# A gated cross-attention and top-1 expert layer: loops written out, attention in groups of eight tiles, outputs stored from the sync queue

## The chip, the cores and the metric

The kernel runs on one core of one Trainium2 chip. The metric is the device time of one execution in microseconds. Below, the engines have the names that the profile uses: PE is TensorE (PEld its weight loads), DVE VectorE, ACT ScalarE, POOL GpSimd, SP SyncE; SPq and ACTq are DMA issues on the queues of SP and ACT.

## The reference

With B = 4 batches of T = 1024 queries and 1024 keys, width 512, 16 heads of 32:

```python
q = layernorm(x) @ W_q;  k, v = split(ctx @ W_kv)
attn = softmax((q k^T + position_bias) * sqrt(32))          # per batch and head
x = x + tanh(g_xattn) * ((attn v) @ W_proj)
z = layernorm(x)
e = argmax(mean_t(z) @ Wr + br)                             # one expert of 8 per batch
x = x + tanh(g_ffn) * (relu(z @ W1[e] + b1[e]) @ W2[e] + b2[e])
```

## The kernel before

Each engine has its own written-out program; semaphores tie them together. There is no planner: the order in each program is the order of the code.

**Stage 1, projections of q, k, v** (0 to 302 us). Eight pieces of 512 tokens. Operands are split into a high and a low part, and each product is three matmuls (hi hi, hi lo, lo hi; line 967, in the first piece also 990). q, k and v go to DRAM (`q_scr`, `k_scr`, `v_scr`). The last piece already computes the scores of four attention tiles between its products.

**Stage 2, attention** (302 to some 1313 us). A tile is 128 queries of one head and batch against 1024 keys: 8 tiles a batch, 32 a head, 512 in all. Eight tiles are called a group below; a head has four, the kernel 64. For each tile:

- PE makes the scores, two matmuls of 128x512 into a pair of the banks 0 to 3 (line 979).
- DVE adds the bias and takes the row minimum in one instruction (line 784), writing `xs`, which holds 8 tiles.
- ACT takes the exponential in place, with the row sum (line 547).
- POOL inverts the sums of two tiles (line 450) and scales both (line 454).
- PE transposes the tile in eight 128x128 pieces, two halves of four (line 1049), into three rotating banks 4 to 6. DVE copies each tile's first half to `probsT` (line 844), ACT its second (line 513, `copy_half`).
- When a batch's eight tiles are copied, PE multiplies them with `v_sb` (line 1060, PV): 8 keys' tiles, 8 matmul instructions each in the profile, in four bursts of two keys' tiles (`KEYS_AT`). ACT copies the sum to `y_stage` and issues four DMAs of 32 KB to `y_scr` (line 623).

The transposes run `LAG = 4` tiles behind the scores. The order on PE is scores(n), perhaps a PV burst, both transposed halves of n - 4; on DVE add_bias(n), copy of n - 4; on ACT exponential(n), copy of n - 4. SP loads `pack` (q and k of a head and batch), `v_sb` and `bias_sb` (8 tiles of 512 KB a head, each used for the four batches) for the next head, each as its buffer comes free.

**Stage 3, output projection, layer norm, routing** (to some 1427 us). Eight pieces of 512 tokens: y is loaded, split by ACT and POOL (`y_hl`, lines 513 and 468), multiplied (line 1099), added to x on DVE (line 904), normalised by POOL (line 486, `z2`) and transposed (line 1126). POOL's y_hl of piece t+2 follows its z2 of piece t. The expert of batch 0 is known after piece 3, and SP then loads its first weights.

**Stage 4, experts** (to the end). 8 pieces by 16 chunks of the hidden width: `hidden` (line 1163) and `result` (line 1178), 12 matmuls each. DVE splits the weights (lines 874, 876). The last piece's `z2_transposes` stand inside the first chunks, and the last batch's routing follows.

Loops over heads and batches run the first and last time as code of their own and the middle as a hardware loop (`repeat`), so register arithmetic stands before many waits.

## Time and profile before

| | us |
|---|---|
| median of 3 runs (2124.44 to 2128.12) | 2126.48 |
| the profiled execution | 2127.87 |
| its span, first to last instruction | 2126.0 |
| PE busy | 2075.3 (98%) |
| DVE busy | 1494.5 (70%) |
| ACT busy | 1188.5 (56%) |
| POOL busy | 928.9 (44%) |

Times in the rows are counted from the start of the span. Matmuls overlap: a row's duration is from its start to a modelled end, so the distance from start to start tells the rate. In the chain of waits each piece is the time that the piece adds to the chain. "x8" is a number of hardware instructions; one PV instruction of the program stands as two in the profile.

### The profile page before, as it was taken

The numbers are of one execution on the slowest core, as the hardware profiler recorded it, in microseconds if no ns is written. First come the engines' busy times: TensorE is split into PE (matmuls) and PEld (weight loads), VectorE is DVE, ScalarE is ACT, GpSimd is POOL, SyncE is SP. The second block draws the span as 40 slices with busy tenths as digits, with TensorE's granted clock in tenths as the row PEclk, the third lists the DMA queues.
The fourth block names the chain that finished last, engine by engine and source line by source line (L and its number), as shares of the span: only waits on it lengthen the run. The fifth ranks groups of instructions, "written<-read, shape, count | busy, mean of one in ns | idle before, by whom it ended". The sixth has DMA issues, their size and how long they took to land.

```text
span 2126.0 us, 42535 instructions
## 1 busy us (share of the span) xinstructions
PE 2075.3 (98%) x14112; PEld 1604.6 (75%) x14112; DVE 1494.5 (70%) x2312; ACT 1188.5 (56%) x2083; POOL 928.9 (44%) x894
## 2 busy tenths in 40 slices
PE   8998999999999999999999999989999999999999
PEld 7886876776777776767767766878888888888887
DVE  6443459999999999999999995455546645566454
ACT  3222258988888898888889884322222222222222
POOL 1111227777777777777777775760101101011010
PEclk9999999999999999999999999989999999999999
DMA  8576366645554654555565434983434434335341
GB/s 294 201 254 244 133 221 183 173 123 133 152 164 144 178 162 118 139 158 155 156 175 156 116 95 155 315 305 101 159 97 156 145 113 163 115 132 163 100 129 60
DMA packets 163388, 341.88 MB, mean 161 GB/s; under 512 B 19442, under 2 KB 52210, under 8 KB 161266
## 3 DMA queue, kind: packets, MB, share of 16 engines
q1 hardware_dynamic: 115714, 265.39, 41.4%
q10 hardware_dynamic: 47600, 75.52, 10.0%
q8 instruction: 45, 0.74, 0.1%
q14 instruction: 29, 0.24, 0.0%
HBM read 265.34 MB, written 75.50 MB: 160 GB/s over the span
## 4 chain that ended last, share of the span: by engine, by line
PE 92%; issue 3%; DVE 2%; DMA 1%; ACT 1%; POOL 1%; ACTq 0%; DVEq 0%; SPq 0%; POOLq 0%
PE bank L1049 23%; PE bank L1178 16%; PE bank L1163 16%; PE bank L1060 12%; PE bank L979 11%; PE bank L967 9%; PE bank L1099 4%; DMA q_scr<-qk_out 1%; PE bank L1126 1%; POOL z L486 1%; PE bank L1014 1%; PE bank L990 1%; ACT probsT L513 0%; DVE xs L784 0%; DVE qk_out L774 0%
## 5 line engine op out<-in xcount | busy, mean ns | idle before, releaser
L784 DVE CUSTOM_DVE_ANT_0 xs<-bank,bias_sb 128x1024 f32<-128x1024 f32 x512 | 624.3, 1219 | 73.3 <-PE bank L979 73.3
L547 ACT ACTIVATE xs<-xs,exp_bias 128x1024 f32<-128x1024 f32 x512 | 588.7, 1150 | 110.8 <-DVE exp_bias L784 108.3
L454 POOL TENSOR_SCALAR xs<-xs,inv_sum 128x1024 f32<-128x1024 f32 x512 | 569.2, 1125 | 41.4 <-POOL inv_sum L450 38.3
L1049 PEld LDWEIGHTS bank<-ident,xs 128*128 128x128 f32 x4096 | 458.7, 141 | 163.5 <-POOL xs L454 85.6
L1049 PE MATMUL bank<-ident,xs 128*128 128x128 f32 x4096 | 547.3, 276 | 19.7 <-ACT probsT L513 14.7
L708 ACT ACTIVATE h_full<-bank,b_sb 128x512 f32<-128x512 f32 x128 | 88.2, 689 | 516.5 <-PE bank L1163 508.9
L979 PE MATMUL bank<-pack 128*128 128x512 f32 x1024 | 364.1, 437 | 2.4 <-DVE qk_out L774 2.4
L844 DVE COPY probsT<-bank 128x512 f32<-128x512 f32 x512 | 351.3, 686 | 19.0 <-PE bank L1049 19.0
L1163 PE MATMUL bank<-zT_u,w_hi 128*128 128x512 f32 x1024 | 315.5, 389 | 0.8 <-DVE w_lo L876 0.8
L936 DVE TENSOR_TENSOR h_lo<-h_full,h_hi 128x512 fp32r<-128x512 f32 x128 | 98.4, 769 | 301.9 <-ACT h_hi L711 301.8
L513 ACT ACTIVATE probsT<-bank 128x512 f32<-128x512 f32 x512 | 296.6, 579 | 9.5 <-PE bank L1049 9.5
L450 POOL TENSOR_TENSOR inv_sum<-row_sum,minus_one 128x2 f32<-128x2 f32 x256 | 178.1, 696 | 244.6 <-ACT xs L547 244.6
L1060 PE MATMUL bank<-probsT,v_sb 128*32 128x256 f32 x4096 | 274.6, 387 | 0.0
L1163 PEld LDWEIGHTS bank<-zT_u,w_hi 128*128 128x128 f32 x1024 | 192.0, 188 | 41.0 <-DVE w_lo L876 1.2
L1060 PEld LDWEIGHTS bank<-probsT,v_sb 128*32 128x32 f32 x4096 | 107.7, 109 | 136.7 <-issue 92.6
L1178 PE MATMUL bank<-w_hi,h_hi 128*128 128x512 f32 x512 | 200.3, 391 | 0.2 <-DVE h_lo L936 0.2
L1178 PE MATMUL bank<-w_lo,h_hi 128*128 128x512 f32 x512 | 199.7, 390 | 0.0
L1178 PE MATMUL bank<-w_hi,h_lo 128*128 128x512 f32 x512 | 199.6, 390 | 0.0
L1163 PE MATMUL bank<-zT_u,w_lo 128*128 128x512 f32 x512 | 199.2, 389 | 0.0
L504 POOL TENSOR_TENSOR x<-x,b_gated 128x512 f32<-128x512 f32 x32 | 54.9, 1743 | 321.9 <-DMA x<-x_scr 321.8
L876 DVE TENSOR_TENSOR w_lo<-w_raw,w_hi 128x1024 fp32r<-128x1024 f32 x128 | 166.9, 1304 | 4.4
L979 PEld LDWEIGHTS bank<-pack 128*128 128x128 f32 x1024 | 154.9, 191 | 3.5 <-DVE qk_out L774 2.8
(99 smaller groups left out, 2189.0 us busy)
## 6 DMA issues: line engine op xcount, KB each, us to landing
bias_sb<-bias SPq DMA_DIRECT2D x128, 512.0 KB, 5.4
pack<-q_scr SPq DMA_DIRECT2D x128, 256.0 KB, 5.0
pack<-k_scr SPq DMA_DIRECT2D x128, 256.0 KB, 5.4
w_raw<-W1c SPq DMA_DIRECT2D x128, 256.0 KB, 2.7
w_raw<-W SPq DMA_DIRECT2D x128, 256.0 KB, 2.9
k_scr<-qk_out ACTq DMA_DIRECT2D x32, 512.0 KB, 3.5
q_scr<-qk_out ACTq DMA_DIRECT2D x32, 512.0 KB, 7.4
xin<-x SPq DMA_DIRECT2D x8, 1024.0 KB, 6.9
```

Of the source, the lines that this page charges most:

```text
L450: pool.tensor_tensor(inv_sum[:, i:i + 2], row_sum[:, i:i + 2], minus_one[:, :], ALU.pow).then_inc(inverted, 1)
L454: pool.tensor_scalar(xs[:, k, :], xs[:, k, :], inv_sum[:, k:k + 1], 0.0, ALU.mult, ALU.add).then_inc(normalised, 1)
L513: return act.activation(out, in_, ACT.Copy)
L547: act.activation(xs[:, i, :], xs[:, i, :], ACT.Exp, bias=exp_bias[:, i:i + 1], scale=-1.0, accum_out=row_sum[:, i:i + 1]).then_inc(exp_rea ...
L784: dve.tensor_tensor_reduce(out=xs[:, j % NX, :], in0=scores_bank(j), in1=bias_sb[:, qt, :], scale=-INV_SCALE, scalar=3.4e38, op0=ALU.add, ...
L844: dve.tensor_copy(probsT[:, b % 2, 0:4, qt * P:(qt + 1) * P], bank[:, pT_bank(jt, 0), :].rearrange("p (k q) -> p k q", q=P)).then_inc(dve_ ...
L967: last = pe.matmul(bank[:, 4 + i % 4, :], lhs(a, ct), rhs(m, ct), start=(ct == 0 and n == 0), stop=(ct == CT - 1 and n == 2))
L979: last = pe.matmul(bank[:, 2 * (j % 2) + half, :], pack[:, b, 0, qt * P:(qt + 1) * P], pack[:, b, 1, half * TB:(half + 1) * TB], start=Tru ...
L1049: last = pe.transpose(bank[:, pT_bank(j, half), k * P:(k + 1) * P], xs[:, j % NX, kt * P:(kt + 1) * P], ident[:, :])
L1060: last = pe.matmul(bank[DH * q:DH * q + DH, Y_BANK, 0:QW], v_sb[:, b, kt, :], probsT[:, b % 2, kt, q * QW:(q + 1) * QW], start=(kt == 0), ...
L1163: last = pe.matmul(bank[:, H_BANK + f % 2, :], w[:, f % NW, 0, cs_], zT[u][:, l, ct, :], start=(ct == 0 and i == 0), stop=(ct == CT - 1 an ...
L1178: last = pe.matmul(bank[:, j, :], a[:, f % 2, js], w[:, f % NW, 1, :], start=(f == 0 and i == 0), stop=(f == NF - 1 and i == 2))
```

## The change

- `repeat` is a plain loop at build time: all heads and batches are written out, and no register arithmetic is left before waits.
- Attention is ordered in groups of eight tiles by one list for each engine. Transposes run behind the scores by seven tiles at least (14 at the group's start), and scores and half tiles' transposes alternate in an uneven pattern. The keys of PV come in two bursts of four.
- Halves are dealt to ACT and DVE by a table of eight each (`ACT_COPIES`, `DVE_COPIES`).
- The last piece of stage 1 computes the scores of eight tiles.
- `y_scr` is laid out so that a batch's output is one DMA of 128 KB, issued by SP (`store_output`) between its loads; each of y's two loads becomes four.
- PE does 36 transposes of the identity before the first product; in the first piece DVE measures x ahead of the low parts of k, and ACT, DVE and PE take Wq's split and z's transposes in another order.
- At the end of attention the last PV stands behind two projections, and ACT's split of y for piece 1 behind the copy of the last PV output.
- At the end of stage 3, ACT makes the high parts of the first z and of the first two weight chunks, DVE the low parts in eight pieces between its additions; SP waits for the first expert before it loads y of piece 6. The last z2 transposes stand after the results of chunk 1 and before that of chunk 2.

```diff
-def repeat(eng, n, body):
-
-    body(0)
-    with eng.bass.Fori(1, n - 1, 1, engines=bass.OrderedEngineSet([eng.engine]), hint_back_edge=True) as i:
+def repeat(n, body):
+
+    for i in range(n):
         body(i)
...
 
-        LAG = 4
         NX = 8
         TILES = B * NQ
         ALL = H * TILES
-        PV0 = NQ + LAG + 1
-        KEYS_AT = ((), (0, 1), (), (2, 3), (), (4, 5), (), (6, 7))
+
+        ACT_COPIES = ((0, 0), (0, 1), (1, 0), (1, 1), (2, 1), (5, 0), (7, 0), (7, 1))
+        DVE_COPIES = ((2, 0), (3, 0), (3, 1), (4, 0), (4, 1), (5, 1), (6, 0), (6, 1))
         QW = T // 4
...
+        def pT_bank(h3, j, half):
+
+            return 4 + (2 * TILES * h3 + 2 * j + half) % 3
+
+        def outside(h, j):
+
+            return isinstance(h, int) and not 0 <= TILES * h + j < ALL
+
+        def half_tile(h, h3, j, half):
+
+            b, qt = j % TILES // NQ, j % NQ
+            return (probsT[:, b % 2, half * 4:half * 4 + 4, qt * P:(qt + 1) * P],
+                    bank[:, pT_bank(h3, j, half), :].rearrange("p (k q) -> p k q", q=P))
...
+            def store_output(h, b):
+                sp.wait_ge(y_taken, B * h + b + 1)
+                sp.dma_start(y_scr[b, h, :, :], y_stage[:, b % 2, :]).then_inc(y_stored[b % 2], 16)
...
+                store_output(h - 1, 0)
                 load_pack(h, 2)
                 load_bias(h, 0)
                 load_bias(h, 1)
                 load_v(h, 1)
+                store_output(h - 1, 1)
                 for qt in range(2, NQ):
                     load_bias(h, qt)
                 load_pack(h, 3)
                 load_v(h, 2)
+                store_output(h - 1, 2)
                 load_v(h, 3)
-
-            repeat(sp, H, head_loads)
+                store_output(h - 1, 3)
+
+            repeat(H, head_loads)
...
                 if t >= HB:
                     sp.wait_ge(y_lo_ready, t - HB)
                     sp.wait_ge(y_lo_first, CT)
+                of = y_scr[b, :, :, :].rearrange("(c i) (q d) t -> i q d c t", i=4, q=4)
                 for q in range(2):
-                    sp.dma_start(y[:, u, :, q * (TB // 2):(q + 1) * (TB // 2)],
-                                 y_scr[b, 2 * u + q, :, :].rearrange("(c p) t -> p c t", p=P)).then_inc(y_loaded[u], 16)
+                    for i in range(4):
+                        sp.dma_start(y[DH * i:DH * i + DH, u, :, q * (TB // 2):(q + 1) * (TB // 2)],
+                                     of[i, 2 * u + q, :, :, :]).then_inc(y_loaded[u], 16)
 
...
                 sp.dma_start(x_in[:, u, :, :], x[b, u * TB:(u + 1) * TB, :].rearrange("(j p) n -> p j n", p=P)
                              ).then_inc(x3_loaded[u], 16)
 
+            store_output(H - 1, 0)
             load_y(0, 0, 0)
             load_y(1, 0, 1)
+            store_output(H - 1, 1)
             load_x(0, 0, 0)
             load_x(1, 0, 1)
-            for t in range(2, NT - 1):
+            store_output(H - 1, 2)
+            store_output(H - 1, 3)
+            for t in range(2, NT - 2):
...
+            load_y(NT - 2, B - 1, 0)
             sp.wait_ge(z_stored[0], 16)
             load_z(0)
-            for f in range(NW):
-                load_w(first_expert, 0, f)
+            load_w(first_expert, 0, 0)
+            load_w(first_expert, 0, 1)
+            load_x(NT - 2, B - 1, 0)
+            load_y(NT - 1, B - 1, 1)
+            load_w(first_expert, 0, 2)
+            load_w(first_expert, 0, 3)
             load_b1(first_expert, 0)
-            load_x(NT - 1, B - 1, HB - 1)
+            load_x(NT - 1, B - 1, 1)
...
+            def heads(h, h3=None):
+                h3 = h % 3 if h3 is None else h3
+                for g in range(B):
+                    t = NQ * g
+                    for j in range(t - 9, t - 4):
+                        late_exponent(h, j)
+                    copy_half(h, h3, t - 11, 0)
+                    late_exponent(h, t - 4)
+                    take_output(h, g - 3)
+                    copy_half(h, h3, t - 9, 0)
+                    copy_half(h, h3, t - 9, 1)
+                    copy_half(h, h3, t - 8, 0)
+                    copy_half(h, h3, t - 8, 1)
+                    copy_half(h, h3, t - 7, 0)
+                    copy_half(h, h3, t - 7, 1)
+                    late_exponent(h, t - 3)
+                    copy_half(h, h3, t - 6, 1)
+                    late_exponent(h, t - 2)
                     if is_last(h, H):
-                        if j % 8 == 2:
-                            ct = j // 8
-                            if ct == 0:
-                                act.wait_ge(wp_loaded, 16)
-                            copy(wp_hi[:, ct, :], wp_raw[:, ct, :]).then_inc(wp_hi_ready, 1)
-                        if j >= TILES - CT:
-                            ct = j - (TILES - CT)
-                            if ct == 0:
-                                act.wait_ge(y_loaded[0], 32)
-                            copy(y_hl[:, 0, 0, ct, :], y[:, 0, ct, :]).then_inc(y_hi_first, 1)
...
+                if t == NT - 4:
                     split_hi(0, 0)
+                    for f in range(2):
+                        act.wait_ge(w_loaded[f], 32)
+                        copy(w_hi[:, f, :, :], w_raw[:, f, :, :]).then_inc(w_hi_ready, 1)
...
+            def heads(h, h3=None, only=None):
+                h3 = h % 3 if h3 is None else h3
+                for g in range(B) if only is None else (only,):
+                    t = NQ * g
+                    seam = isinstance(h, int) and h == 0
+                    for j in range(t - 2, t + 1):
+                        if not (seam and j < NQ):
+                            add_bias(h, j)
+                    copy_half(h, h3, t - 6, 0)
+                    for j in range(t + 1, t + 3):
+                        if not (seam and j < NQ):
+                            add_bias(h, j)
+                    copy_half(h, h3, t - 5, 0)
+                    copy_half(h, h3, t - 5, 1)
+                    copy_half(h, h3, t - 4, 0)
+                    copy_half(h, h3, t - 4, 1)
+                    for j in range(t + 3, t + 5):
+                        if not (seam and j < NQ):
+                            add_bias(h, j)
+                    copy_half(h, h3, t - 3, 1)
+                    copy_half(h, h3, t - 2, 0)
+                    if not (seam and t + 5 < NQ):
+                        add_bias(h, t + 5)
+                    copy_half(h, h3, t - 2, 1)
...
+            def first_piece(i):
+
+                if i < CT:
+                    dve.wait_ge(z4_hi_ready, 1)
+                    last = dve.tensor_tensor(zT[0][:, 1, i, :], z_in[:, i, :], raw(zT[0][:, 0, i, :]), ALU.subtract)
+                    if i == CT - 1:
+                        last.then_inc(z4_lo_ready, 1)
+                else:
+                    f, l = (i - CT) // 2, i % 2
+                    dve.wait_ge(w_hi_ready, f + 1)
+                    last = dve.tensor_tensor(w_lo[:, f, l, :], w_raw[:, f, l, :], raw(w_hi[:, f, l, :]), ALU.subtract)
+                    if l:
+                        last.then_inc(w_lo_ready, 1)
 
...
+            def spin():
+
+                pe.wait_ge(ident_ready, 2)
+                for _ in range(36):
+                    pe.transpose(bank[:, 0, 0:P], ident[:, :], ident[:, :])
...
+            def turn(h, h3, j, half):
+                if outside(h, j):
+                    return
+                if isinstance(h, int) and TILES * h + j == 0 and half == 0:
+
+                    pe.wait_ge(dve_out, 2 * CT * NT)
+                if half == 0:
+                    pe.wait_ge(normalised, TILES * h + j + 1)
+                bank_free(h, j, half)
+                for k in range(4):
+                    kt = 4 * half + k
+                    last = pe.transpose(bank[:, pT_bank(h3, j, half), k * P:(k + 1) * P],
+                                        xs[:, j % NX, kt * P:(kt + 1) * P], ident[:, :])
+                last.then_inc(pT_ready, 1)
...
+            def heads(h, h3=None, only=None):
+                h3 = h % 3 if h3 is None else h3
+                for g in range(B) if only is None else (only,):
+                    t = NQ * g
+
+                    late = not (isinstance(h, int) and h == 0 and g < 2)
+                    turn(h, h3, t - 14, 0)
+                    turn(h, h3, t - 14, 1)
+                    if late:
+                        scores(h, t - 7)
+                        scores(h, t - 6)
+                    turn(h, h3, t - 13, 0)
+                    outputs(h, g - 3, range(0, NKT // 2))
+                    turn(h, h3, t - 13, 1)
+                    turn(h, h3, t - 12, 0)
+                    turn(h, h3, t - 12, 1)
+                    if late:
+                        scores(h, t - 5)
+                    turn(h, h3, t - 11, 0)
+                    if late:
+                        scores(h, t - 4)
+                    turn(h, h3, t - 11, 1)
+                    turn(h, h3, t - 10, 0)
+                    outputs(h, g - 3, range(NKT // 2, NKT))
+                    if late:
+                        scores(h, t - 3)
+                    turn(h, h3, t - 10, 1)
+                    turn(h, h3, t - 9, 0)
+                    if late:
+                        scores(h, t - 2)
+                    turn(h, h3, t - 9, 1)
+                    if late:
+                        scores(h, t - 1)
+                    turn(h, h3, t - 8, 0)
+                    turn(h, h3, t - 8, 1)
+                    turn(h, h3, t - 7, 0)
+                    if late or g == 1:
+                        scores(h, t)
+                    turn(h, h3, t - 7, 1)
...
-            tail_transposes(2)
-            tail_transposes(3)
-            outputs_at(H, 4)
             project(0, 1)
-            for j in range(5, PV0):
-                outputs_at(H, j)
+            outputs(H, -1, range(NKT))
             project(0, 2)
             project(0, 3)
 
@@ -1195,18 +1328,18 @@
                             hidden(t, u, f + 1)
                         elif not (is_last(b, B) and u == HB - 1):
                             hidden(t + 1, (u + 1) % HB, 0)
-                        if begin and f == 0:
+                        if begin and f == 2:
...
+                        result(t, f)
+                        if begin and f == 1:
 
                             z2_transposes(NT - 1, 0)
                             z2_transposes(NT - 1, 1)
-                        if begin and f == 3:
-                            router(B - 1)
-                        result(t, f)
-                        if begin and f == 0:
-                            z2_transposes(NT - 1, 2)
-                            z2_transposes(NT - 1, 3)
```

The order on PE in the middle of attention, before: scores (`pack`), a PV burst of 8 program instructions (`probsT,v_sb`), two halves of transposes (`ident,xs`).

```order
L979 MATMUL bank<-pack 128x512 [waits biased,pack_loaded2]
L979 MATMUL bank<-pack 128x512
L1060 MATMUL bank<-probsT,v_sb 32x256 x8
L1049 MATMUL bank<-ident,xs 128x128 [waits act_copied,normalised]
L1049 MATMUL bank<-ident,xs 128x128 x3
L1049 MATMUL bank<-ident,xs 128x128 [waits dve_copied]
L1049 MATMUL bank<-ident,xs 128x128 x3
L979 MATMUL bank<-pack 128x512 [waits biased]
L979 MATMUL bank<-pack 128x512
```

The same place now: PV is a burst of 16 that follows a half tile's transposes, and score pairs stand between halves of tiles. From it the first of a group's two bursts:

```order
L1079 MATMUL bank<-pack 128x512 [waits biased]
L1079 MATMUL bank<-pack 128x512
L1079 MATMUL bank<-pack 128x512 [waits biased]
L1079 MATMUL bank<-pack 128x512
L1167 MATMUL bank<-ident,xs 128x128 [waits act_copied,normalised]
L1167 MATMUL bank<-ident,xs 128x128 x3
L1182 MATMUL bank<-probsT,v_sb 32x256 [waits v_loaded2,y_taken,act_copied,dve_copied]
L1182 MATMUL bank<-probsT,v_sb 32x256 x15
L1167 MATMUL bank<-ident,xs 128x128 [waits dve_copied]
L1167 MATMUL bank<-ident,xs 128x128 x3
```

The burst was moved from between scores and transposes to between two halves of one tile, and is twice as long; its other half comes 12 rows later.

The order on ACT, before (a tile: exponential, then its copy) and now (a group: exponentials in a run of six, copies in a run of six):

```order
L547 ACTIVATE xs,row_sum<-xs,exp_bias 128x1024 [waits biased]
L611 ISA
L513 ACTIVATE probsT<-bank 128x4x128 [waits pT_ready]
L546 REGISTER_ALU
L547 ACTIVATE xs,row_sum<-xs,exp_bias 128x1024 [waits biased]
L611 ISA
L513 ACTIVATE probsT<-bank 128x4x128 [waits pT_ready]
```

```order
L539 ACTIVATE y_stage<-bank 128x256 [waits y_stored0,pv_ready]
L539 ACTIVATE probsT<-bank 128x4x128 [waits pT_ready] x2
L539 ACTIVATE probsT<-bank 128x4x128 [waits pT_ready,pv_ready]
L539 ACTIVATE probsT<-bank 128x4x128 [waits pT_ready] x3
L575 ACTIVATE xs,row_sum<-xs,exp_bias 128x1024 [waits biased]
L539 ACTIVATE probsT<-bank 128x4x128 [waits pT_ready]
L575 ACTIVATE xs,row_sum<-xs,exp_bias 128x1024 [waits biased] x6
L539 ACTIVATE probsT<-bank 128x4x128 [waits pT_ready]
```

The copy to `y_stage` stays on ACT; the four DMA issues that followed it are gone from its queue. They are now one on SP, where before the load of `v_sb` for batch 1 was followed at once by the loads of bias tiles 2 to 7 of the next head, each behind its own wait:

```order
L273 ISA [waits pv_ready]
L273 DMA v_sb<-v_scr 128x256
L32 REGISTER_ALU
L278 ISA [waits biased]
L278 DMA bias_sb<-bias 128x1024
```

```order
L290 DMA bias_sb<-bias 128x1024 [waits biased] x2
L281 DMA v_sb<-v_scr 128x256 [waits pv_ready]
L286 DMA y_scr<-y_stage 128x256 [waits y_taken]
L290 DMA bias_sb<-bias 128x1024 [waits biased] x6
```

Now the store, with its wait for ACT's copy, stands between.

## Rows read from the trace of the kernel before

**Rows 1.** Page, part 4: the chain that ended last, shares by engine

```profile
PE 92%; issue 3%; DVE 2%; DMA 1%; ACT 1%; POOL 1%; ACTq 0%; DVEq 0%; SPq 0%; POOLq 0%
```

**Rows 2.** Busy time by stage: length, then busy us (and count) of PE, PEld, DVE, ACT, POOL, clock, DMA

```profile
302.00:1289.00 987.00, 970.96 (x9055) 695.35 (x9056) 907.76 (x1520) 882.57 (x1586) 740.70 (x762) 1.00 0.54 152
...
1313.30:1427.30 114.00, 105.89 (x532) 88.12 (x530) 59.03 (x127) 34.87 (x70) 73.53 (x64) 0.95 0.85 298
1427.30:2126.00 698.70, 694.32 (x3065) 573.60 (x3063) 378.01 (x418) 174.07 (x265) 57.56 (x35) 1.00 0.38 126
```

**Rows 3.** Chain of waits, attention in steady state: start us, us, what

```profile
638.81 0.47 PE bank L979 x2
639.27 1.00 PE bank L1060 x16
640.27 1.02 PE bank L1049 x8
...
641.77 0.87 PE bank L1049 x8
```

**Rows 4.** Chain, the last PV of attention

```profile
1309.73 3.59 PE bank L1060 x64
```

**Rows 5.** Chain, the same place of the first and the sixth head

```profile
362.05 1.04 PE bank L1060 x16
...
673.83 1.04 PE bank L1060 x16
```

**Rows 6.** Timeline of ACT and DVE: start us, us, engine line op out<-in xcount

```profile
290.04 1.15 ACT L547 ACTIVATE xs<-xs,exp_bias 128x1024 f32<-128x1024 f32 x1
...
702.21 1.21 DVE L784 CUSTOM_DVE_ANT_0 xs<-bank,bias_sb 128x1024 f32<-128x1024 f32 x1
...
702.88 0.58 ACT L513 ACTIVATE probsT<-bank 128x512 f32<-128x512 f32 x1
...
703.35 0.68 DVE L844 COPY probsT<-bank 128x512 f32<-128x512 f32 x1
...
703.47 1.15 ACT L547 ACTIVATE xs<-xs,exp_bias 128x1024 f32<-128x1024 f32 x1
```

**Rows 7.** Instructions of the tile y_stage: duration ns min/median/max

```profile
L513 ACT ACTIVATE y_stage<-bank x64: 371/374/385, 333.1 to 1313.4; 128x256 f32<-128x256 f32 x64
```

**Rows 8.** From transposes, scores and copies to those that wait for them (timelines; chain)

```profile
703.43 0.71 PE L979 MATMUL bank<-pack 128*128 128x512 f32 x2
...
704.29 1.22 DVE L784 CUSTOM_DVE_ANT_0 xs<-bank,bias_sb 128x1024 f32<-128x1024 f32 x1 [0.26 <-PE bank L979]
...
1303.74 2.04 PE L1049 MATMUL bank<-ident,xs 128*128 128x128 f32 x16
...
1304.38 0.69 DVE L844 COPY probsT<-bank 128x512 f32<-128x512 f32 x1 [7.21 <-PE bank L1049]
...
363.28 0.59 ACT probsT L513
```

**Rows 9.** Loads into bias_sb, 310 to 1300 us

```profile
DMA to landing us min/median/max: 3.6/5.4/7.7
```

**Rows 10.** Chain, before the first Q products

```profile
31.98 1.67 issue
```

**Rows 11.** Instructions of the tile y_hl on ACT and POOL

```profile
L513 ACT ACTIVATE y_hl<-y x11: 617/1916/1922, 1286.7 to 1385.1; 128x2048 fp32r<-128x2048 f32 x7, 128x512 fp32r<-128x512 f32 x4
L468 POOL TENSOR_TENSOR y_hl<-y,y_hl x7: 4578/4602/4613, 1308.3 to 1389.8; 128x2048 fp32r<-128x2048 f32 x7
```

**Rows 12.** End of the projection: waits; timeline of POOL; chain

```profile
PE bank L1126 <- POOL z L486: 8.1, 2, 5.1
...
1386.85 3.02 POOL L486 TENSOR_SCALAR z<-x,rstd,shift 128x512 f32<-128x512 f32 x4 [0.17 <-POOL shift L479]
...
1399.50 7.84 POOL L486 TENSOR_SCALAR z<-x,rstd,shift 128x512 f32<-128x512 f32 x4 [0.17 <-POOL shift L479]
...
1427.34 4.12 PE bank L1178 x12
```

363 lines of the change are left out of this document (179 added, 184 removed).

## The prediction

> **What bounds the kernel now.** I read the page's shares and its chain first, then the busy time by stage, then the chain inside one stage, then the other engines' rows beside it. The chain that ended last is 92% TensorE [rows 1], so only what shortens or delays TensorE counts. The stages [rows 2] show where there is something to win. In the feed-forward stage 3065 matmuls take 698.7 us, 0.228 us each, with no gap. Nothing is to be had there. In attention (302 to 1289) TensorE is also busy nearly all the time, 971 of 987 us, but its time is not all matmul time. The chain in steady state [rows 3] shows the price of each piece: eight transposes cost 0.87 us, two score matmuls 0.47 us, 16 PV matmuls (two keys) 1.00 us, and the eight transposes right behind a PV burst 1.02 us instead of 0.87. So a short burst costs 1.15 us. A 64-matmul burst takes 3.59 us [rows 4], so 48 more matmuls cost 2.59 us, 0.054 us each, and the first 16 would by that rate be 0.86. Each burst thus carries about 0.29 us that its matmuls don't explain (0.14 going in, 0.15 coming out).
>
> Eight tiles cost 4 x (1.00 + 1.02 + 0.87) + 8 x 0.47 = 15.32 us, a head of four such groups 61.3 us. The same place of two heads, five heads apart, stands at 362.05 and 673.83 [rows 5]: 62.36 us a head. The missing 1.1 us is a pause at each head's start, where PV is followed by ScalarE's late copy of 0.59 us and not by a transpose. I put it to ScalarE's restart at the loop's edge.
>
> ScalarE and VectorE run just below TensorE [rows 6]. Back to back, an exponential starts 1.16 us after the last one (290.04 after 288.88); a copy starts 1.15 us after an exponential (702.88 after 701.73), an exponential 0.59 us after a copy. A group on ScalarE is 8 x 1.15 + 8 x 0.59 + 0.37 for the y copy [rows 7] = 14.3 us. On VectorE bias to copy is 1.14 and copy to bias 0.60, 13.9 us a group.
>
> The projection stage is 114 us, of which 105.9 busy [rows 2]. TensorE waits there twice for GpSimd's normalisation, 8.1 us in all, 5.1 the longest [rows 12].
>
> **The change, part by part** (sums against the profiled execution, 2127.87 us, span 2126.0; the median of the runs is 2126.48, 1.4 lower, inside their spread).
>
> *Attention, steady.* The group keeps its 8 score pairs (3.76) and 64 transposes (8 x 0.87 = 6.96). PV goes from four bursts of 16 to two of 32, each 1.00 + 16 x 0.054 + 0.15 = 2.01 us, 4.02 together for 4.60. The group becomes 14.74 us, 0.58 less. What the trace doesn't show is a burst entered from transposes and left into scores. It lies between no price at either edge (14.15 us a group) and twice the price (15.3). I take the price of the nearest row.
>
> The row shows that a change between 128-wide transposes and 32-wide PV costs 0.15 us on leaving [rows 3]. The Trainium skill, TensorEngine Tiling (Array Packing), in its rules on modes, says that changing the tiling mode, not just the tile, drains TensorE. The trace agrees, and by the rule half of the switches are saved, as in the sum.
>
> *Does anything stop 14.74?* With three transpose banks each half tile waits for a copy three halves back. I walk ScalarE's circle: from the transposes of tile t-10, second half, TensorE needs 3 x 0.435 + 2 x 0.47 = 2.25 us to those of t-8, 0.64 us until a copy can start [rows 8], four copies 2.36, exponential 1.15, copy 0.59, six exponentials 6.90, copy 0.59 and 0.14 us until TensorE goes on (363.28 to 364.00 in rows 8). That is 14.62 us, only 0.12 under TensorE. VectorE's tightest spot has no slack: from the scores of t-3 it needs 0.86 us until the bias starts [rows 8], 1.15, a copy of 0.60 and 0.1, against 2.69 us of TensorE work. So I add 0.12 us a group for such touches: 14.86. Bounds: 0 and 0.5.
>
> *Ramp and tail.* The first block has two tiles' transposes (2.3 us), the second no PV and is held by ScalarE's 13.9. Then 61 full blocks, one with seven score pairs (14.4), one with six tiles' transposes, two bursts and a wait for the last exponentials and GpSimd, 2.4 us by the same walk (5.2 + 4.0 + 2.4 = 11.6), and the last PV, 3.75. Sum: 2.3 + 13.9 + 61 x 14.86 + 14.4 + 11.6 + 3.75 = 952.5 us. Before, 302.05 to 1313.32 less two projections of 2.95 is 1005.4 us. Four more score pairs go into the stage before (1.9 us). **Attention: -51.0 us**, the heads' pauses (15 x 1.1) among them.
>
> *Output stores.* Four DMA issues a group leave ScalarE's queue; they lie beside its work. On SyncE the store waits for y_taken, and bias tiles 2 to 7 of the next head stand behind it. The store of batch 1 can go at 11.7 us of its block, the third bias is issued at about 12.3 and VectorE wants it at 17.5, 5.2 us later. Loads land in 3.6 to 7.7, median 5.4 [rows 9], the first of a batch sooner. I take 0; the bounds are 0 and 15 x 2.5 = 37 us.
>
> *Start.* 36 transposes run while TensorE idles until 5.69. They end near 7.5 and cost what they give. The reordered first block should save most of the 1.67 us before its Q products [rows 10]. **-1.5** (-2.3 to +1.5, if VectorE waits for x at its new place). Seam: **-0.5**.
>
> *Projection.* y_hi(1) now stands behind the last y copy: 0.5 + 1.92 + 4.60 + 0.1 = 7.1 us [rows 11] against 5.5 us of projections. **+1.6.** Of y's DMAs, eight for two, SyncE pays some 4 us a tile in a stage of 12.7 us a tile; hidden. In the last two tiles GpSimd's normalisation takes 7.84 us in place of 3.02 while VectorE splits weights [rows 12], and after a wait TensorE runs its next 12 matmuls in 4.12 us where 12 x 0.228 = 2.74 is usual. Four such stretches (two of matmuls, two of transposes) add about 5.4, so with the waits 13.5 us. Now VectorE has 0.7 us pieces, ScalarE makes the casts, and the last transposes go behind two more result steps (some 14 us of cover for 9.5). VectorE still has three or four such pieces beside the normalisations, some 2.5 us of theirs may show. **-11** (0 to -13.5).
>
> The row shows GpSimd slowed 2.6 times by VectorE's work. The Trainium skill, Trainium Architecture — The Big Picture, says that VectorE and GpSimd contend for one SBUF port pair as an exclusive lock. By that rule each VectorE piece that holds the pair adds its own time to GpSimd's; the trace agrees (6.9 us of VectorE splits, 4.8 us longer).
>
> *Loops.* Straight code has no pause in the feed-forward stage, where two loop edges also show none [rows 2]. I cost it at nothing beside the heads' pauses.
>
> The Trainium skill, Runtime: NRT & Kernel Launch, Instruction fetch mechanics, says that a taken branch to a page that isn't held forces a fetch and that crossing a block in straight code is mostly hidden. The pause per head agrees; the feed-forward loop shows no such pause.
>
> **Sum:** -51.0 - 0.5 - 1.5 + 1.6 - 11 = -62.4, so 2127.87 - 62.4 = **2065.5 us**.
>
> **Rivals.**
> (a) ScalarE or VectorE becomes the bound: the circle above has 0.12 us of slack, and three latencies longer by 0.2 make the group about 15.3. For it: no slack at four places. Against: every duration comes from a row. 61 x 0.44 = 27 more: **2092 us**.
> (b) The heads' pause isn't the loop's but belongs to the first tile of a head. For it: I haven't seen the branch cost time elsewhere. Then 15 x 1.1 = 16 stay: **2082 us**. This is the case where "no loops" does nothing.
> (c) The burst costs nothing on entry from transposes: 128 x 0.14 = 18 less: **2047 us**. The circle of 14.62 speaks against most of it.
> (d) The bias tiles behind the store come late. Each head then waits for the landing less 5.2 us. At the longest landing seen, 7.7, that is 37 us: 2103. It becomes slower than before only if the third bias lands over 5.2 + 62.4 / 15 = 9.4 us after its issue; at 10 us it would be 15 x 4.8 = 72 us: **2137 us**. Against: the longest landing in 990 us was 7.7 [rows 9].
>
> **Chances.** Forecast 0.55, (a) 0.2, (b) 0.1, (c) 0.05, (d) 0.1, of which 0.03 past the point where it is slower. The range of 8 in 10 runs from 2049 (the steady group at ScalarE's circle, the full 13.5 at the end) to 2098, which takes in (a) and (b) and a part of (d). A measurement of this kernel can tell about 0.2% from no change. Faster by more than that 0.96, within it 0.01, slower 0.03.
>
> **What would show it.** In the new chain: PV bursts of 32 at 1.86 us followed by transposes of 0.15 us more; score tiles of the same place one group apart at 14.7 to 14.9 us, four groups without a pause at a head. VectorE without a wait for bias DMA. The wait for GpSimd's z gone, or under 2 us. A new wait of about 1.6 us before the first projection of tile 1. It is wrong if groups stand at 15.2 or more, if transposes wait for ScalarE's copies in every group, or if the head's pause is still there.

## The result and the profile after

The changed kernel takes 2074.4 us in the median of 4 runs (2073.8 to 2075.3), the kernel before 2126.1 beside it (4 runs, 2124.4 to 2128.1). The ratio is 0.9757, 95% interval 0.974 to 0.9774. The forecast was 2065.5. The profiled execution took 2074.9 us for a span of 2073.1, so the span is 52.9 us shorter than before; the sum had said 62.4.

Three lines of the page of the changed kernel (`q8` is the queue that loads instructions: count, MB, share of the DMA engines):

```profile
span 2073.1 us, 37051 instructions
...
q8 instruction: 114, 1.87, 0.4%
...
PE 94%; DVE 2%; DMA 1%; ACT 1%; POOL 1%; issue 1%; SPq 0%; ACTq 0%; DVEq 0%; POOLq 0%
```

TensorE is on 94% of the chain for 92% [rows 1]. One group of eight tiles in the middle of attention, from the chain of waits of the changed kernel (start, duration, engine and line; L1182 is PV, L1167 the transposes, L1079 the scores):

```profile
409.92 1.86 PE bank L1182 x32
411.79 1.46 PE bank L1167 x12
...
415.48 1.86 PE bank L1182 x32
417.34 0.67 PE bank L1079 x2
...
420.24 1.43 PE bank L1167 x12
...
422.14 1.31 PE bank L1167 x12
...
424.80 1.86 PE bank L1182 x32
```

Two bursts of 32 matmuls stand where four of 16 stood [rows 3]. From burst to the same burst is 14.88 us here, and 14.86 in the mean of the five groups before it. No engine but TensorE is in the chain. The transposes behind a burst take 1.46 us for twelve where twelve elsewhere take 1.31, and the scores behind the second burst 0.67 for 0.46, so leaving a burst costs 0.15 and 0.20 us. This line of the window with both stages shows that the projections' end won nothing (us; busy us of each engine with instructions; granted clock, DMA share, GB/s):

```profile
1260.56:1374.50 113.94, 106.26 (x521) 87.36 (x522) 52.79 (x126) 36.65 (x69) 67.60 (x61) 0.96 0.85 283
```

The window has the same length as in the kernel before, 113.98 us (1313.32 to 1427.30, 1427.30 being the stage's end in [rows 2]), and TensorE is as long busy in it. Its waits there, from the changed kernel's list of waits (engine, line, who released it: us in total, times, longest), and VectorE's rows at the place:

```profile
PE bank L1259 <- POOL z L512: 4.4, 1, 4.4
PE bank L1241 <- DVE x L1002: 1.9, 1, 1.9
PE bank L1241 <- POOL y_hl L494: 1.3, 1, 1.3
```

```profile
1321.84 0.75 DVE L1002 SCALAR_TENSOR_TENSOR x<-bank,gates,x_in 128x512 f32<-128x512 f32 x1 [1.10 <-PE bank L1241]
1335.34 0.69 DVE L982 TENSOR_TENSOR zT_u<-z_in,zT_u 128x512 fp32r<-128x512 f32 x1 [12.75 <-ACT zT_u L539]
```

The old waits for GpSimd's z at tiles 6 and 7 [rows 12] are gone. A new one stands one tile earlier. VectorE's first small split comes right behind the first x addition of tile 5 and waits 12.75 us for ScalarE's cast of z, which is queued behind ScalarE's last work of tile 4. The other x additions of tile 5 stand behind the split, then GpSimd's normalisation of tile 5, then TensorE.

### The profile page after: what moved, and what is told of

Its sections match the earlier page's. It is cut to its first block, busy times and chain, and to the rows that moved or that the text cites. A ratio compares the mean times of both kernels' runs of the same rounds, so it can differ in the third digit from the quotient of the medians.

```text
span 2073.1 us, 37051 instructions
## 1 busy us (share of the span) xinstructions
PE 2043.7 (99%) x14148; PEld 1636.1 (79%) x14148; DVE 1484.7 (72%) x2315; ACT 1174.2 (57%) x2085; POOL 921.7 (44%) x894
## 3 DMA queue, kind: packets, MB, share of 16 engines
q8 instruction: 114, 1.87, 0.4%
## 4 chain that ended last, share of the span: by engine, by line
PE 94%; DVE 2%; DMA 1%; ACT 1%; POOL 1%; issue 1%; SPq 0%; ACTq 0%; DVEq 0%; POOLq 0%
PE bank L1167 22%; PE bank L1296 17%; PE bank L1311 16%; PE bank L1079 12%; PE bank L1182 11%; PE bank L1064 11%; PE bank L1241 4%; DMA q_scr<-qk_out 1%; PE bank L1259 1%; PE bank L1121 1%; DMA xin<-x 0%; DVE xs L851 0%; ACT xs L575 0%; DVE stats L813 0%; POOL y_hl L494 0%
## 5 line engine op out<-in xcount | busy, mean ns | idle before, releaser
L851 DVE CUSTOM_DVE_ANT_0 xs<-bank,bias_sb 128x1024 f32<-128x1024 f32 x512 | 609.8, 1220 | 30.8 <-PE bank L1079 30.4
L575 ACT ACTIVATE xs<-xs,exp_bias 128x1024 f32<-128x1024 f32 x512 | 582.4, 1144 | 13.4 <-DVE exp_bias L851 13.3
L1167 PEld LDWEIGHTS bank<-ident,xs 128*128 128x128 f32 x4096 | 467.6, 140 | 104.6 <-issue 44.6
L1167 PE MATMUL bank<-ident,xs 128*128 128x128 f32 x4096 | 536.2, 274 | 6.5 <-DVE qk_out L833 2.4
L912 DVE COPY probsT<-bank 128x512 f32<-128x512 f32 x512 | 334.5, 685 | 21.5 <-PE bank L1167 21.5
L1079 PE MATMUL bank<-pack 128*128 128x512 f32 x1024 | 347.3, 430 | 0.0
L539 ACT ACTIVATE probsT<-bank 128x512 f32<-128x512 f32 x512 | 290.2, 595 | 74.5 <-PE bank L1167 65.7
L1182 PE MATMUL bank<-probsT,v_sb 128*32 128x256 f32 x4096 | 247.3, 382 | 0.0
L1182 PEld LDWEIGHTS bank<-probsT,v_sb 128*32 128x32 f32 x4096 | 120.1, 109 | 87.6 <-issue 21.3
L1079 PEld LDWEIGHTS bank<-pack 128*128 128x128 f32 x1024 | 158.4, 190 | 32.9 <-issue 25.5
```

Source lines behind the costliest of these rows:

```text
L539: return act.activation(out, in_, ACT.Copy)
L575: act.activation(xs[:, i, :], xs[:, i, :], ACT.Exp, bias=exp_bias[:, i:i + 1], scale=-1.0, accum_out=row_sum[:, i:i + 1]).then_inc(exp_rea ...
L851: dve.tensor_tensor_reduce(out=xs[:, j % NX, :], in0=scores_bank(j), in1=bias_sb[:, qt, :], scale=-INV_SCALE, scalar=3.4e38, op0=ALU.add, ...
L912: dve.tensor_copy(to, of).then_inc(dve_copied, 1)
L1079: last = pe.matmul(bank[:, 2 * (j % 2) + half, :], pack[:, b, 0, qt * P:(qt + 1) * P], pack[:, b, 1, half * TB:(half + 1) * TB], start=Tru ...
L1167: last = pe.transpose(bank[:, pT_bank(h3, j, half), k * P:(k + 1) * P], xs[:, j % NX, kt * P:(kt + 1) * P], ident[:, :])
```

## The experiments

All were timed beside the kernel before. Where a difference to the changed kernel is given, it is between medians of runs on different chips; medians of the kernel before differed by up to 1.9 us from chip to chip, so under 2 us I trust only the traces.

**1. Loops written out, all engines.**

```diff
-    body(0)
-    with eng.bass.Fori(1, n - 1, 1, engines=bass.OrderedEngineSet([eng.engine]), hint_back_edge=True) as i:
-        body(i)
-    body(n - 1)
+    for i in range(n):
+        body(i)
```

> The kernel before with nothing changed but that every engine's loops are written out when the program is built. Theory (the 1.1 us pause at each head is the loop's restart on ScalarE): 15 x 1.1 = 16 us less, some 2110 us, and two places four groups apart in the chain stand 61.3 us apart instead of 62.36. Rival (the pause belongs to the first tile of a head, whatever the loop): 62.36 stays and the time is 2126, within 2 us.

Measured: 2127.5 us, ratio 1.0 (0.999 to 1.001). The rival holds, the pause is still there. TensorE's rows at a head's first transposes (L1058 PV, L1047 transposes), and the chain at the same place:

```profile
423.71 1.07 PE L1058 MATMUL bank<-probsT,v_sb 128*32 128x256 f32 x16
425.75 1.06 PE L1047 MATMUL bank<-ident,xs 128*128 128x128 f32 x8 [0.97 <-ACT probsT L511]
```

```profile
424.94 0.19 ACT xs L545
425.13 0.49 ACT probsT L511
425.62 0.14 issue
425.75 1.06 PE bank L1047 x8
```

The transposes wait for a copy of ScalarE (0.49), which stands behind an exponential. The trace of the kernel before could have told this, too. A turn of TensorE's loop begins with the scores of the head's first tile, and the pause stands four tiles later. At the head of [rows 5] with the pause behind 673.83, the loop's edge is this piece of the chain:

```profile
665.64 0.53 PE bank L979 x2
```

Two score matmuls elsewhere take 0.47 [rows 3], and 0.47 at this edge in run 1. So the edge costs TensorE 0.06 us there, and the pause is not at it. That leads back to the banks. Before, half tile u of a head uses transpose bank u modulo 3, and a head has 64 half tiles. 64 is not a multiple of 3, so at a new head the turn begins anew, and the first half tile takes the bank that the half tile just before it used. The line `before = u - 3 if u >= 3 else (63, 61, 62)[u] - 2 * TILES` says it. It must wait for the copy of the half tile just before it, where all others have three half tiles of time or more.

**2. The loop of TensorE alone written out** (`for h in range(H): heads(h)` for `repeat(pe, H, heads)`).

> The kernel before with TensorE's attention loop alone written out; ScalarE, VectorE, GpSimd and SyncE keep theirs. Theory (ScalarE's restart is late, TensorE only waits for its copy): no gain, 2124 to 2127 us, 62.3 us a head. Rival (the pause is TensorE's own jump back): the whole 16 us go, 2110 us. Halfway between would say that several engines restart late together.

Measured: 2125.7 us, ratio 0.9994 (0.9984 to 1.0003). No gain, as the theory said, but run 1 had already taken the theory's reason away: with no loop left there is no restart of any engine.

**3. Loops written out, and the banks turn on over the heads' edge.**

```diff
-        def pT_bank(j, half):
-            return 4 + (2 * j + half) % 3
+        def pT_bank(n, half):
+            return 4 + (2 * n + half) % 3
...
-                u = 2 * j + half
-                before = u - 3 if u >= 3 else (63, 61, 62)[u] - 2 * TILES
-                tile = n - j + before // 2
-                if not (isinstance(tile, int) and tile < 0):
-                    pe.wait_ge(act_copied if before % 2 else dve_copied, tile + 1)
+                before = 2 * n + half - 3
+                if before >= 0:
+                    pe.wait_ge(act_copied if before % 2 else dve_copied, before // 2 + 1)
```

The transposes and both copies name the bank by `n` as well.

> The kernel before, loops written out, and the three transpose banks go on in turn over the heads' edge (half tile n of the whole attention uses bank n modulo 3) where they began anew at each head, so that the first half tile of a head had to wait for the copy of the half tile just before it. Theory (this restart of the banks is the pause, the loop only forced it): 15 x 1.05 = 16 us less than with the loops alone written out, 2111 us, 61.3 us a head. Rival (the pause comes from the y copy or from the first score of a head): 62.35 us a head stays, 2127 us.

Measured: 2109.6 us, ratio 0.9924 (0.9905 to 0.9942), which is 16 us less. The same place in TensorE's rows, now without a wait (L1056 PV, L1045 transposes):

```profile
423.58 1.07 PE L1056 MATMUL bank<-probsT,v_sb 128*32 128x256 f32 x16
424.59 1.09 PE L1045 MATMUL bank<-ident,xs 128*128 128x128 f32 x8
```

From 320 to 1240 us TensorE waits for nothing in this run. The head's pause was the restart of the bank turn. The loop caused it only through the code: one loop body serves every head, so it can't start a head at another bank. The changed kernel names the banks by `h3 = h % 3`. The 16 us are measured in the old order; the changed kernel was not timed with the banks begun anew. A loop kept, with banks that turn on inside it, was not tried either.

**4. Long bursts in the old order.** Run 1's edit and

```diff
-        KEYS_AT = ((), (0, 1), (), (2, 3), (), (4, 5), (), (6, 7))
+        KEYS_AT = ((), (0, 1, 2, 3), (), (), (), (4, 5, 6, 7), (), ())
```

> The kernel before, loops written out, and its PV work in two bursts of 32 matmuls (places 1 and 5 of eight) in place of four of 16; scores, transposes, copies, lag of four as before. Theory (each burst saved is worth 0.29 us and nothing else is in the way): 0.58 us a group, 63 groups, 37 us below the run that only writes the loops out, some 2073 us. Rival (with the old deal of copies, even halves to VectorE, odd ones to ScalarE, a 2 us burst starves the copying engines and the wait comes back): half of it or less is left, 2090 us or more.

Measured: 2216.6 us, ratio 1.0417 (1.04 to 1.0435): 90 us slower, more than the rival said. Its chain:

```profile
414.37 1.86 PE bank L1058 x32
...
417.25 0.48 PE bank L977 x2
...
417.86 1.22 DVE xs L782
419.10 0.62 DVE probsT L842
...
419.76 0.66 PE bank L1047 x4
...
422.62 1.86 PE bank L1058 x32
```

Four tiles now take 8.25 us (414.37 to 422.62) for 7.66, and the pause of a head grows to 2.9 us (from 636.13 to 647.30 it is 11.17 from burst to burst). In the old order VectorE does bias, copy, bias, copy. During the long burst its next copy waits for transposes that stand behind the burst (its waits for transposes from 420 to 1200 us are 84.2 us for 10.8 in the kernel before), and then TensorE waits for VectorE's bias and copy, 1.22 and 0.62 us. So in the old order long bursts lose, at least at these two places; others were not tried.

**5. The changed order with four bursts.**

```diff
-                    outputs(h, g - 3, range(0, NKT // 2))
+                    outputs(h, g - 3, range(0, 2))
                     turn(h, h3, t - 13, 1)
                     turn(h, h3, t - 12, 0)
+                    outputs(h, g - 3, range(2, 4))
...
                     turn(h, h3, t - 11, 0)
+                    outputs(h, g - 3, range(4, 6))
...
-                    outputs(h, g - 3, range(NKT // 2, NKT))
+                    outputs(h, g - 3, range(6, NKT))
```

> The changed kernel with PV in four bursts of 16 matmuls again, the first where the first long burst stood, the last where the second stood, two between them; everything else as in the change. Theory (a burst's two edges cost some 0.30 us on TensorE): two more bursts a group, 0.6 x 62 = 37 us more, 2111 us, and groups 15.4 to 15.5 us apart. Rival (the gain of the long bursts came from fewer stops for copies, the edges cost little): at most 10 us more, 2084 us.

Measured: 2127.1 us, ratio 0.9996 (0.9986 to 1.0006): 53 us above the change, as much as the whole change wins, and 16 more than the 2111 expected. Its chain:

```profile
415.81 1.00 PE bank L1182 x16
416.81 0.59 PE bank L1167 x4
417.40 0.00 issue
417.40 0.66 PE bank L1167 x4
...
420.55 1.00 PE bank L1182 x16
421.55 0.66 PE bank L1079 x2
```

The group is 15.72 us, 0.85 more. Of this 0.28 is entering (four times 1.00 less two times 1.86), 0.35 leaving (0.15 once more, 0.20 once more), and 0.22 a stop of the next weight load for a copy of VectorE's (four transposes at 0.66 for 0.44). So a burst's two edges cost 0.63 / 2 = 0.31 us, for the 0.29 that I used, and the theory holds as far as the edges go. The 0.22 is a wait, not an edge: three quarters of the 53 us are the bursts' own.

Run 3 has four bursts too, in the old order, and 2109.6 us (a group is 15.34 from 419.82 to 435.16 in its chain). So with four bursts the new order is the slower one, by some 17 us. It wins nothing by itself. It lets the long bursts pay, and both together bring 35 us (2109.6 to 2074.4) on top of the banks' 16.

**6. ScalarE given more to do.**

```diff
+                    if 0 < h < H - 1:
+                        act.wait_ge(wp_loaded, 16)
+                        wait_count(act, dosed, 2 * (B * (h - 1) + g))
+                        for i in range(2):
+                            copy(dose[:, i, :], wp_raw[:, 0, 0:QW]).then_inc(dosed, 1)
```

> The changed kernel with two more copies of 128 x 256 values a group on ScalarE (0.37 us each, from SBUF to SBUF, nobody reads them), after the exponential of tile t-2, in heads 1 to 14: 56 groups. Theory (my walk: ScalarE's circle from the transposes of t-10 to their next wait is 14.62 us, 0.23 under the 14.85 of the group): 0.74 - 0.23 = 0.5 us a group, 28 us more, 2102 us. Rival (all of the 1.17 us that ScalarE idles in a group is slack): at most 3 us more, 2077 us.

Measured: 2077.6 us, ratio 0.9768 (0.9751 to 0.9784), 3.2 us above the change. The rival is nearly right. The group is 14.93 us. From 420 to 1200 TensorE's weight loads wait 13.4 us for ScalarE's copies where they waited 0.2. So 0.74 us more work cost 0.07 a group. ScalarE's slack was about 0.67 us a group, not my 0.12 to 0.23. The changed kernel's rows of ScalarE show where most of the walk's excess lies. I had priced a copy at 0.59 us, about its duration. An exponential starts 0.48 us behind the start of a copy (372.08 to 372.56), and four copies in a row take 2.21 (376.31 to 378.52) where I had 2.36. Put in with 1.13 to 1.14 us for an exponential, these give 14.1 to 14.2 for the circle of 14.62.

**7. VectorE's splits one to three additions later.**

```diff
-                    piece = 3 * (t - (NT - 3)) + j
-                    if j < TT - 1 and 0 <= piece < CT + 4:
+                    piece = 4 * (t - (NT - 2)) + j
+                    if 0 <= piece < CT + 4:
```

> The changed kernel with VectorE's eight small splits of the first expert's data put behind the x additions of tiles 6 and 7 (four a tile) in place of 5, 6 and 7 (three, three, two). Theory (the splits of tile 5 wait 12.75 us for ScalarE's cast and hold up the normalisation of tile 5, the 6.3 us of waits and the slower clock after them being what the projection end lost): 6 to 9 us less, 2066 us. Rival (the waits only move on, to GpSimd's normalisation of tile 6 or 7 with VectorE's splits beside it): within 2 us of 2074.

Measured: 2072.2 us, ratio 0.9743 (0.9726 to 0.9759). Only 2.2 us less in the times, 3.5 in the span, much nearer the rival than the theory. The waits for x and z are gone; two others have come (its list of waits of TensorE, 1255 to 1420, and the row of SyncE's queue):

```profile
PE bank L1241 <- POOL y_hl L494: 4.1, 2, 2.8
PE bank L1259 <- ACT z2T L732: 2.6, 1, 2.6
```

```profile
1320.22 12.31 SPq L359 DMA_DIRECT2D y<-y_scr  x8
```

2.8 of the 4.1 us are for y tile 7. Since the outputs are stored in one piece, a y tile is eight DMA issues. They take 5 to 6 us for the earlier tiles and 12.3 here, behind z, two weight chunks and x, 1 MB each, and the last lands 12.8 us later still. The prediction had called these issues hidden.

**8. Splits, casts and loads moved together.** Run 7, ScalarE's casts behind tile 5 (`if t == NT - 3`), and on SyncE y tile 7 and x tile 6 ahead of z and the weights.

> As the run with the eight splits behind tiles 6 and 7, and two things more: ScalarE's casts of the first expert's data stand one tile later (behind tile 5), and on SyncE the loads of y tile 7 (eight issues that took 12.3 us behind two weight chunks and z) and of x tile 6 go ahead of z and the weights. Theory (with the splits moved, the late landing of y tile 7 is what holds TensorE, 6.7 us of waits and the slower clock behind them): 5 to 7 us less than with the splits alone, 2066 us, the waits there under 2 us in all. Rival (z or the first weights, now later, hold up the start of the feed-forward stage): within 2 us of 2072, the wait standing before the first hidden product.

Measured: 2073.5 us, ratio 0.9753 (0.9737 to 0.9769). Neither came: y tile 7 was no longer waited for, z and the weights were in time, and yet nothing was won over run 7. The waits of the change are back, one tile later, and so is VectorE's:

```profile
PE bank L1259 <- POOL z L512: 4.2, 1, 4.2
PE bank L1241 <- DVE x L1002: 1.9, 1, 1.9
```

```profile
1347.84 0.69 DVE L982 TENSOR_TENSOR zT_u<-z_in,zT_u 128x512 fp32r<-128x512 f32 x1 [12.27 <-ACT zT_u L539]
```

I had moved the cast by one tile together with the splits, and so put the first split right behind it again. That is a mistake of this run's edit, and the clearest evidence for the cause: what costs TensorE 6 us of waits is a split placed right behind the first addition of a tile while its cast stands behind ScalarE's work of the tile before, wherever the two are.

**9. ScalarE's cast of y tile 1 ahead of the last output copy** (the two lines `take_output(H, -1)` and `y_hi_of(1)` changed over).

> The changed kernel with ScalarE's cast of y tile 1 ahead of the last output copy in place of behind it. Theory (TensorE's 1.3 us wait before the first projection of tile 1 is the cast's place behind the last PV burst): 1.3 us less, 2073 us, and no wait there. Rival (another wait takes its place, for y's last output or the x additions): 2074 us as before. A difference of 1.3 us is under what the times can tell; the wait in the trace decides.

Measured: 2072.1 us, ratio 0.9743 (0.9727 to 0.9759). The wait of 1.3 us is gone from the trace. But the wait for z grew from 4.4 to 6.1 us, so TensorE waits 8.0 us there in all, where it had waited 7.6. Still, from the end of the last PV burst to the first hidden product it is 106.3 us for 108.6, 2.3 less, as the times say. The matmuls ahead of the wait for z ran at a granted clock of 1.00 and 0.98 (1335 to 1345 us) where they had 0.73 and 0.92, so TensorE reached that wait earlier. The twelve projection matmuls behind it took 3.89 us for 4.62. What waits cost is thus not their sum alone: the slower stretch behind them counts as well.

**10. Output stores from ScalarE's queue, in one piece** (issued behind the copies of tile t-7, SyncE's `store_output` calls left out).

> The changed kernel with the output stores issued from ScalarE's queue, one piece each as in the change, instead of from SyncE's; the bias loads so have nothing ahead of them that waits for an output. Theory (on SyncE the store costs nothing, since the bias tiles behind it land in time, and an issue lies beside ScalarE's work): within 2 us of 2074. Rival 1 (the stores on SyncE hold bias tiles back): 2 us less or more than that. Rival 2 (an issue a group of some 0.3 us stops ScalarE): 62 x 0.3 = 19 us more at most, 2093 us.

Measured: 2075.9 us, ratio 0.9765 (0.9748 to 0.9781). 1.5 us above the change, not to be told from none. So which queue issues the store makes no difference that these times can tell. Four stores of 32 KB against one of 128 KB was not tried.

**11. The first head's loads spread.**

```diff
+                sp.wait_ge(zT_ready, CT * (NT - 2))
                 load_pack(0, 0)
-                for qt in range(6):
-                    load_bias(0, qt)
+                load_bias(0, 0)
+                load_bias(0, 1)
                 sp.wait_ge(v_stored, 16)
                 load_v(0, 0)
+                sp.wait_ge(zT_ready, CT * (NT - 1))
...
                 load_v(0, 1)
+                load_bias(0, 2)
+                load_bias(0, 3)
                 sp.wait_ge(zT_ready, CT * NT)
+                load_bias(0, 4)
+                load_bias(0, 5)
```

> The changed kernel with SyncE's loads for the first head spread over the last three tiles of the stage before (at tile 6's turn the first pack, two bias tiles and v; at tile 7's the second pack, two bias tiles; the last four bias tiles at the end) in place of one burst during tile 5. Theory (the 8.2 us wait of TensorE near 195 us, there before and after the change, is q's stores standing in the DMA engines behind that burst): it goes, 8 us less or a little more, 2066 us. Rival (another stretch of full DMA takes its place in tile 6 or 7, or the first scores wait for bias): 2072 us or more.

Measured: 2064.2 us, ratio 0.9709 (0.9693 to 0.9725), 10 us below the change and 11.0 in the span. The wait that goes, in the changed kernel's list from 150 to 300 us, and a row of ScalarE behind it:

```profile
PE bank L1121 <- DVE z_lo L884: 8.4, 2, 8.2
```

```profile
191.17 0.60 ACT L539 ACTIVATE qk_out<-bank 128x512 fp32r<-128x512 f32 x1 [8.91 <-DMA q_scr<-qk_out]
```

ScalarE waits here for a store of q, while SyncE issues 16 loads from 179.9 to 191.9 us. That first wait is not the burst's alone. Without the burst it is still 7.22 us, in run 11's rows of ScalarE, and it is the next three that shrink, from 2.77, 3.02 and 3.01 us to 0.65, 0.64 and 0.67:

```profile
189.00 0.60 ACT L545 ACTIVATE qk_out<-bank 128x512 fp32r<-128x512 f32 x1 [7.22 <-DMA q_scr<-qk_out]
190.24 0.60 ACT L545 ACTIVATE qk_out<-bank 128x512 fp32r<-128x512 f32 x1 [0.65 <-DMA q_scr<-qk_out]
```

The four are 17.7 us with the burst and 9.2 without, 8.5 less, about TensorE's wait of 8.2. Behind that wait TensorE had a granted clock of 0.66 from 200 to 210 us; in run 11 it has 1.00. This is outside the change; the kernel before had a wait of 8.3 us at the same place.

**12. All that helped.** Runs 9 and 11, the splits of run 7, SyncE's order of run 8, and ScalarE's cast of z behind that of y tile 7:

```diff
                 if t + 2 < NT:
                     y_hi_of(t + 2)
+                if t == NT - 3:
+                    split_hi(0, 0)
...
-                if t == NT - 4:
-                    split_hi(0, 0)
+                if t == NT - 3:
                     for f in range(2):
```

> The changed kernel with four moves together: the first head's loads spread as in the run before; y tile 1's cast ahead of the last output copy; the eight splits behind tiles 6 and 7, ScalarE's cast of z one tile ahead of them, right behind the cast of y tile 7 (its weight casts behind the stores of tile 5), so that no split waits for a cast; y tile 7 and x tile 6 loaded ahead of z and the weights. Theory (the splits waited because they followed the cast too closely, in the change and again in the run where I moved both): from 2064.2 of the spread loads, 1.3 to 2.3 less for the cast of y and 6 to 8 less for the waits at the projection's end: 2055 us, TensorE's waits from the last PV burst to the first hidden product under 1 us in all. Rival (a load that lands late takes their place again, y tile 7 or z): 2060 to 2063 us.

Measured: 2052.6 us (5 runs, 2052.1 to 2054.9), ratio to the kernel before 0.9652 (0.9639 to 0.9666). It is 73.8 us below the kernel before and 22 below the change, 2.4 better than expected. From the last PV burst on TensorE waits once (its list of waits, whole kernel up to 1430 us):

```profile
PE bank L1266 <- POOL z L518: 1.7, 1, 1.7
```

That is above the 1 us expected. One split took 4.49 us in place of 0.67 (VectorE's and GpSimd's rows of this run):

```profile
1327.90 4.49 DVE L989 TENSOR_TENSOR zT_u<-z_in,zT_u 128x512 fp32r<-128x512 f32 x1
1333.57 0.67 DVE L989 TENSOR_TENSOR zT_u<-z_in,zT_u 128x512 fp32r<-128x512 f32 x1
```

```profile
1327.25 4.58 POOL L500 TENSOR_TENSOR y_hl<-y,y_hl 128x2048 fp32r<-128x2048 f32 x1
```

It began 0.65 us into GpSimd's split of y and ended 0.56 us after it. The first split still waited for its cast, 2.25 us, as the load of z landed only at 1324 us.

## Why the prediction came out as it did

The total came out 9 us from the forecast, and the step that failed is the projection's end, forecast at -11. Two other terms had the right size by luck, for their mechanisms were not the ones given: the 0.12 us a group of touches, and the heads' pause.

*Attention, -51.0.* The size was right, within 1.5 us. The stretch from the first transposes (300.86) to the last PV (1260.56), less the two projections' 5.71, is 954.0 us for 952.5 forecast, against 1005.4 before. That is -51.4, and -49.5 with the 1.9 us of the four score pairs that went into the stage before, which the forecast counts in. The price of a burst's edges was right (0.31 for 0.29, run 5).

*The 0.12 us of touches.* Right number, wrong reason: luck. The group is 14.86 to 14.88, but no engine touches TensorE in the steady part, apart from 0.6 us of its weight loads in 780 us. Against my sum of 14.74 the transposes cost 0.15 more (one piece of twelve takes 1.43 for 1.31), leaving into scores 0.05 more, the scores 0.06 less. ScalarE had 0.67 us of slack (run 6), not 0.12, so rival (a) was further away than I gave it. VectorE's slack was not measured.

*The head's pause, 15 x 1.1.* It went, as forecast, and for another reason than I gave. It is not ScalarE's restart (runs 1 and 2) but the restart of the bank turn (run 3: 16 us). Rival (b) was half right: the pause belongs to the first tile of a head, and writing the loops out does nothing by itself. It was wrong that the change leaves it. I had not followed the edit of `pT_bank` to the wait in `bank_free`. The row of 0.59 us of ScalarE's copy in [rows 8] pointed at a wait for one given copy, which a slow restart doesn't explain.

The Trainium skill, Runtime: NRT & Kernel Launch, Instruction fetch mechanics, says that a taken branch out of the held pages stalls the engine for a fetch. The prediction took the pause of a head as agreeing with it; the pause has another cause. At the loop's edge itself the trace shows 0.06 us on TensorE (0.53 for 0.47), and the times show none of it: all loops gone is worth 0 (ratio 1.0, run 1), TensorE's alone also 0 (run 2). Whether these branches leave the held pages, no run shows.

*Start and seam, -1.5 and -0.5.* The first keys of tile 1 start at 43.05 us for 44.61 before, -1.6. Where attention starts (300.86, before 302.05) the kernel is 1.2 us ahead; with the four score pairs my sum had it at -0.1. So that part was 1.1 better than forecast.

*y_hi(1), +1.6.* 1.3 us in the trace; run 9 takes it away.

*Projection end, -11: this is the step that failed.* The stretch from the last PV to the span's end is 812.5 us for 812.7. With the 1.3 above, the end won 1.5 us, where 11 were forecast. That is the 9.5 us between sum and span. I had counted what VectorE's smaller splits do to GpSimd and not what they wait for, nor what is queued behind that wait. Split 0 waits for a cast, and the cast stands on ScalarE behind its work on the last transposes of tile 4, which stand on TensorE behind the four projections of tile 5; split 0 stands behind the first of these. The waits for z at tiles 6 and 7 did go (8.1 us), and 6.3 us of new ones with the same slower stretch behind them came (run 7 removes these and uncovers 5.4 us of others, run 8 brings them back). After the new wait TensorE runs at a granted clock of 0.81 in the 20 us from 1340, as it did after the old ones. The forecast's bound of 0 for this term was the right end.

*y's DMAs, some 4 us a tile, hidden.* They take 5 to 6 us, and are hidden only behind the other wait: 12.3 us of issues for tile 7, and 2.8 us of TensorE once the splits were out of the way (run 7).

*Output stores, 0.* Right. VectorE never waits for bias, and the other queue gives the same time (run 10). The longest landing of a bias tile in attention rose from 7.7 [rows 9] to 12.5 us. That is over rival (d)'s 9.4, but the 9.4 was for the third bias tile of every head, and this was the longest of 120 (median 5.9). Which tile it was stays open; none was waited for.

*Loops, nothing.* Right (run 1).

*The slowing of GpSimd and VectorE.* The prediction set 6.9 us of VectorE's work against the 4.8 us that GpSimd took longer. Casts are in the 6.9; the three subtractions alone, each with two inputs in SBUF, take 5.5 us, which is nearer. In the changed kernel GpSimd's normalisation of tile 6 still takes 7.00 us beside VectorE's work, but TensorE now has other work for that time. In run 12 it is VectorE that stands.

The Trainium skill, SBUF — State Buffer, SBUF: two separate sides, says that an operation of VectorE with two SBUF inputs and one of GpSimd that reads SBUF exclude each other for their whole length, whoever starts first. The row of 4.49 us agrees: the split reads two SBUF operands and ends just behind GpSimd's. By that rule a split that reads one operand from PSUM should not stand behind GpSimd; it was not tried.

What stays open: why, of the two pieces of twelve transposes that follow scores, one takes 1.43 us and the other 1.31.

## What to carry to other kernels

When a pause comes once per loop turn, ask which resource starts its turn anew there (banks, slots) before blaming the branch; a count that the number of buffers doesn't divide is enough. Longer bursts pay on TensorE only if the engines that feed its next work have something queued for the burst's length: in the old order they lost 90 us, in the new order two long ones are 53 us faster than four short ones. An order that only makes room can cost time by itself, here some 17 us. A piece of work that is cut small and dealt in between takes its waits with it: place it one stage behind its producer, or everything behind it in that queue waits too.

## What the runs showed of the hardware

- Changing between 128-wide transposes and 32-wide PV costs TensorE 0.14 us in and 0.15 out; out into 128-wide scores 0.20 (the changed kernel and run 5).
- Eight DMA issues of 128 KB on SyncE take 5 to 6 us behind one load of 1 MB, and 12.3 us behind about 3 MB (run 7).
- With 16 loads issued in 12 us beside them, four stores of 512 KB from another queue kept ScalarE waiting for their buffers 17.7 us in all, and 9.2 us without these loads (run 11).
- On ScalarE a copy of 128x512 lasts 0.58 us, and the exponential behind it starts 0.48 us after the copy's start (the changed kernel, 372.08).
- Behind a wait of 8.2 us TensorE's granted clock was 0.66 for 10 us; with the wait gone it was 1.00 (run 11).
- Straight code for all loops cost no time: the changed kernel's instruction queue and run 1's carried 1.87 MB each, the kernel before's 0.74, and run 1 was as fast as the loops. TensorE's loop edge cost 0.06 us.
